# A four-layer transformer program: new DRAM layout and load order in the attention of layers 0 and 3, and top-4 routing by eight maxima

## What was changed

**Weights.** The attention's eight weights move to tiles of the layer. In layer 0 they are loaded in `setup`, behind the constants and ahead of the clearing of xg; in layer 3 in `route_slots`, behind the routing's own loads. Three semaphores replace one, so that an engine waits for what it reads.

**Layout.** `qk_rows` becomes (q or k, head, part, channel, token) with three parts, one of them a second copy of hi. A stack's even or odd heads are then one transfer of 48 rows, four for a stack and not 12. A piece is stored with three transfers and not two.

**Order.** Pieces go (chunk, half, q or k) and not (chunk, q or k, half), so that a half needs two pieces and waits only for these. SP loads the first half of batch 0 after two pieces, and in the loop stores two pieces, loads, stores two, loads.

**Banks.** Pieces 0 to 2 go to three other banks of PSUM, which are still free, so PE need not wait until `pj` has been read.

**Routing.** One `max` of each tile gives its eight largest keys; the mask is what is above the fourth, and of those equal to it the first ones. Positions come out of a second `max` over position+1 at the chosen experts, and the weights from three operations over 4E elements. The four choices of a token are thereby in another order, which only swaps equal sums.

```diff
 def load_all(nc, sp, x_dram, const, blank, prefetch):
+            for to, of, done in prefetch:
+                sync.dma_start(to, of).then_inc(done, 16)
             sync.wait_ge(loaded, 16 * (1 + len(CONSTS)))
...
+                def eight_best(to, of):
+                    for t in range(NT):
+                        nc.vector.max(to[:, t, :], of[:, t, :]).then_inc(chain, 1)
+                    ch.count += NT
+                    dve.wait_ge(chain, ch.count)
+                def choose():
+                    eight_best(best, key)
+                    last = wide(best[:, :, K - 1:K], E)
+                    ch.link(nc.vector.tensor_tensor(above[:, :, :], key[:, :, :], last, ALU.is_gt))
+                    ch.link(nc.vector.tensor_tensor(eq[:, :, :], key[:, :, :], last, ALU.is_equal))
+                    ch.link(nc.vector.tensor_tensor_scan(over..., within..., eq..., 0.0, ALU.mult, ALU.add))
+                    ch.link(nc.vector.tensor_reduce(m1[:, :, 0], above[:, :, :], AX_X, ALU.add))
+                    ch.link(nc.vector.tensor_scalar(m1[:, :, 0], m1[:, :, 0], -1.0, float(K), ALU.mult, ALU.add))
+                    ch.link(nc.vector.tensor_tensor(over[:, :, :], over[:, :, :], wide(m1, E), ALU.is_le))
+                    ch.link(nc.vector.tensor_tensor(eq[:, :, :], eq[:, :, :], over[:, :, :], ALU.mult))
+                    ch.link(nc.vector.tensor_tensor(sel[:, :, :], above[:, :, :], eq[:, :, :], ALU.add))
...
-                take_best(key, hot, sel, E)
+                choose()
...
-                for j in range(K):
-                    ch.link(nc.vector.tensor_tensor(eq[:, :, :], hot[j][:, :, :], pos[:, :, :], ALU.mult))
-                    ch.link(nc.vector.tensor_reduce(where[:, :, j], eq[:, :, :], AX_X, ALU.add))
+                ch.link(nc.vector.scalar_tensor_tensor(out=key[:, :, :], in0=pos[:, :, :], scalar=1.0, in1=sel[:, :, :],
+                                                       op0=ALU.add, op1=ALU.mult))
+                eight_best(placed, key)
+                ch.link(nc.vector.tensor_scalar(where[:, :, :], placed[:, :, 0:K], -1.0, None, ALU.add))
...
-                for j in range(K):
-                    ch.link(nc.vector.tensor_tensor(eq[:, :, :], hot[j][:, :, :], ex[:, :, :], ALU.mult))
-                    ch.link(nc.vector.tensor_reduce(wt[:, :, j], eq[:, :, :], AX_X, ALU.add))
+                each = [P, NT, K, E]
+                ch.link(nc.vector.tensor_tensor(hot[:, :, :, :], key...broadcast_to(each), placed...broadcast_to(each), ALU.is_equal))
+                ch.link(nc.vector.tensor_tensor(hot[:, :, :, :], hot[:, :, :, :], ex...broadcast_to(each), ALU.mult))
+                ch.link(nc.vector.tensor_reduce(wt..., hot..., AX_X, ALU.add))
...
+        first_banks = [ppT[0][:, :], ppT[1][:, :], pend[:, :, :].rearrange("p t d -> p (t d)")]
-        PIECES = [(c, n, k) for c in range(NC) for n in range(2) for k in range(KD)]
+        PIECES = [(c, n, k) for c in range(NC) for k in range(KD) for n in range(2)]
...
                 def store(i):
+                    heads = slice(HC * k, HC * (k + 1))
+                        for part in parts:
+                            sync.dma_start(qk_rows[n, heads, part, :, c * CHUNK:(c + 1) * CHUNK],
+                                           tiles[i % 2][:, :].bitcast(F32)).then_inc(out[i % 4], 16)
                 def load(b, half):
+                    for i in (2 * half, 2 * half + 1):
+                        sync.wait_ge(hi_out[i], 32 * (c + 1))
+                        sync.wait_ge(lo_out[i], 16 * (c + 1))
                     after(sync, s_done, HS * b + HC * (half - 1))
+                    for n in range(2):
                         for odd in range(2):
+                            rows = qk_rows[n, HC * half + odd:HC * (half + 1):2, :, :, b * SEQ:(b + 1) * SEQ]
+                            sync.dma_start(stack[n][half][64 * odd:64 * odd + ST, :, :].bitcast(F32),
+                                           rows.rearrange("a j d t -> (j d) a t")).then_inc(stacked[half], 16)
+                store(0); store(1); load(0, 0); store(2); store(3)
                 for c in range(NC):
-                    load(2 * c, 0)
                     load(2 * c, 1)
                     load(2 * c + 1, 0)
                     if c + 1 < NC:
-                        for i in range(4 * c + 4, 4 * c + 8):
-                            store(i)
+                        store(4 * c + 4); store(4 * c + 5)
                     load(2 * c + 1, 1)
+                    if c + 1 < NC:
+                        store(4 * c + 6); store(4 * c + 7)
+                        load(2 * c + 2, 0)
```

More of the change, by code:

```diff
@@ L232, in route_slots @@
         eq = sp.sb("eq", [P, NT, E])
-        hot = [sp.sb(f"hot{j}", [P, NT, E]) for j in range(K)]
+        hot = sp.sb("hot", [P, NT, K, E])
+        above = sp.sb("above", [P, NT, E])
+        within = sp.sb("within", [P, NT, E])
+        best = sp.sb("best", [P, NT, 8])
+        placed = sp.sb("placed", [P, NT, 8])
         tot = sp.sb("tot", [P, E, NT])
@@ L275, in _ @@
                     sync.dma_start(bias[:, :], bias_dram[0, :].partition_broadcast(P)).then_inc(w_in, 16)
+                for to, of, loaded in prefetch:
+                    sync.dma_start(to, of).then_inc(loaded, 16)
                 if cleared:
@@ L1136, with small_weights, attention_small @@
 VS = P + DH
-def attention_small(nc, name, const, xT, w, scale, qk_rows, send, resident=()):
+def small_weights(kept, w):
+    tiles = {n: kept.sb(n, [P, KD, D]) for n in ("wq", "wk", "wv", "wo")}
+    tiles |= {n: kept.sb(n, [P, KD]) for n in ("bq", "bk")}
+    tiles |= {n: kept.sb(n, [P, D]) for n in ("bv", "bo")}
+    loads = []
+    for loaded, names in ((kept.sem("qk_in"), ("wq", "bq", "wk", "bk")), (kept.sem("v_in"), ("wv", "bv")),
+                          (kept.sem("o_in"), ("wo", "bo"))):
+        for n in names:
+            if n in ("bv", "bo"):
+                loads.append((tiles[n][:, :], w[n][0, :].partition_broadcast(P), loaded))
+            elif n in ("bq", "bk"):
+                loads.append((tiles[n][:, :], w[n], loaded))
+            else:
+                loads.append((tiles[n][:, :, :], w[n], loaded))
+        tiles[names[0] + "_in"] = (loaded, 16 * len(names))
+    return tiles, loads
+def attention_small(nc, name, const, xT, wts, scale, qk_rows, send, resident=()):
     NH = NB * HS
@@ L1148, in attention_small @@
         sp = Space(nc, ctx, name)
[L1149 to L1152, removed]
+        bias = [wts["bq"], wts["bk"]]
+        bvb, bob = wts["bv"], wts["bo"]
         hi = [sp.sb(f"hi{i}", [P, CHUNK], F32R) for i in range(2)]
@@ L1173, in attention_small @@
         lo_ready = sp.sem("lo_ready")
-        hi_out = [sp.sem(f"hi_out{i}") for i in range(2)]
-        lo_out = [sp.sem(f"lo_out{i}") for i in range(2)]
+        hi_out = [sp.sem(f"hi_out{i}") for i in range(4)]
+        lo_out = [sp.sem(f"lo_out{i}") for i in range(4)]
         stacked = [sp.sem(f"stacked{i}") for i in range(2)]
@@ L1203, in piece_at, with piece_bank @@
             return 4 * c + left // 3 if left % 3 == 0 and left < 12 and 0 <= c < NC else None
+        def piece_bank(i):
+            return first_banks[i] if i < len(first_banks) else pj[:, :]
         def batch_at(slot, ahead):
@@ L1245, in _ @@
+                            sync.dma_start(stack[n][half][64 * odd:64 * odd + ST, :, :].bitcast(F32),
+                                           rows.rearrange("a j d t -> (j d) a t")).then_inc(stacked[half], 16)
+                store(0)
+                store(1)
+                load(0, 0)
+                store(2)
+                store(3)
                 for c in range(NC):
-                    load(2 * c, 0)
                     load(2 * c, 1)
@@ L2171, in program @@
             w_loaded = kept.sem("w_loaded")
+            wts, w_loads = small_weights(kept, {k: a["L0_" + k] for k in SMALL})
             with ExitStack() as first:
```

88 lines of the change are left out of this document (51 added, 37 removed).

## What the kernel has to compute

```python
xn = _layernorm(x)                                    # each layer
Q = (X @ Wq.T + bq).reshape(B, S, 16, 16) * scale     # layers 0 and 3: 16 heads of 16
K = (X @ Wk.T + bk).reshape(B, S, 16, 16) * scale
V = (X @ Wv.T + bv).reshape(B, S, 16, 16)
scores = where(causal, einsum('bqhd,bkhd->bhqk', Q, K), -inf)
out = einsum('bhqk,bkhd->bqhd', softmax(scores), V).reshape(B, S, D) @ Wo.T + bo
...
scores = softmax(xt @ Wg.T)                           # routing: E = 16 (layer 0), 32 (2), 64 (3)
topi = top_k(masked, 4)[1]                            # four experts for each token
weights = take_along_axis(scores, topi)
```

## Baseline

| what | value |
|---|---|
| runs | 2875.21, 2876.47, 2864.63 us; median 2875.21 us |
| profiled execution | 2868.05 us, its span on the core 2866.2 us |
| PE, DVE, ACT, POOL busy | 77%, 48%, 45%, 33% of the span |
| mean granted TensorE clock | 0.884 of full speed |
| routing, first logits to the last DVE operation | 43 to 93 us (layer 0), 1754 to 1818 us (layer 2), 2278 to 2367 us (layer 3) |
| attention, first transfer of weights to the next stage's first | 94 to 410 us (layer 0), 2368 to 2680 us (layer 3) |

### One profiled run, no edit

The page is one execution under the profiler, slowest core; times in us unless marked ns, Lnnn a source line. Parts: engine busy times, 40 slices in busy tenths (PEclk is TensorE's granted clock), DMA queues, the critical chain, the costliest instruction groups (busy, mean ns, idle before and its releaser), DMA issues. The chain is left out here.

```text
span 2866.2 us, 39016 instructions
## 1 busy us (share of the span) xinstructions
PE 2219.9 (77%) x10912; PEld 1713.4 (60%) x10912; DVE 1375.3 (48%) x4424; ACT 1283.4 (45%) x4054; POOL 940.0 (33%) x1039
## 2 busy tenths in 40 slices
PE   3389999997479999999998984466993306999777
PEld 2267776655247777777787762355882204777666
DVE  3445542225347666766674234653334384555234
ACT  1155553331256666676674121373771103556321
POOL 0266650007144333333340000450005204667235
PEclk9899999998689999999999985787996557999898
DMA  5353323324200000000000100510553103222354
GB/s 215 133 183 104 104 72 93 94 84 132 105 1 1 1 1 1 1 1 1 1 1 26 46 31 2 241 72 18 160 160 100 42 0 110 86 77 72 126 175 134
DMA packets 135697, 215.32 MB, mean 75 GB/s; under 512 B 24814, under 2 KB 105158, under 8 KB 133840
## 3 DMA queue, kind: packets, MB, share of 16 engines
q1 hardware_dynamic: 117072, 168.95, 17.7%
q0 software_dynamic: 18432, 44.05, 4.9%
HBM read 137.44 MB, written 81.79 MB: 76 GB/s over the span
## 5 line engine op out<-in xcount | busy, mean ns | idle before, releaser
L1266 POOL TENSOR_TENSOR a_s<-a_s,a_rinv 128x128 f32<-128x128 f32 (+1 forms) x512 | 245.6, 507 | 189.0 <-DVE a_rinv L1428 185.5
L1373 ACT ACTIVATE a_s<-a_s,a_nmax 128x128 f32<-128x128 f32 (+1 forms) x512 | 227.0, 446 | 120.4 <-DVE a_nmax L1421 120.4
L1421 DVE CUSTOM_DVE_ANT_0 a_s<-a_ring,all_cmask 128x128 f32<-128x128 f32 (+1 forms) x512 | 161.9, 354 | 206.7 <-PE a_ring L1306 206.7
L851 POOL DMA_INDIRECT f_yg<-y,l_slot x128 | 126.5, 988 | 377.6 <-issue 361.6
L1808 POOL TENSOR_TENSOR a_rcos<-a_qk,a_cos 128x1280 f32<-128x1280 f32 x32 | 92.9, 2904 | 399.6 <-ACT a_qk L1982 399.6
L211 POOL DMA_INDIRECT xg<-all_xn,l_slot_d x192 | 194.5, 1013 | 38.8 <-issue 38.8
L2083 DVE CUSTOM_DVE_ANT_0 a_s<-a_pS,all_cmask 128x128 f32<-128x128 f32 (+1 forms) x256 | 81.4, 356 | 211.7 <-PE a_pS L1889 211.5
L605 DVE TENSOR_TENSOR e_hid<-e_gate,e_pG 128x128 f32<-128x128 f32 (+1 forms) x192 | 59.4, 309 | 234.9 <-ACT e_gate L580 234.9
L1324 PE MATMUL a_pv<-a_pT,a_v 128*128 128x256 f32 x512 | 163.2, 402 | 0.7
L494 POOL DMA_INDIRECT e_yg<-y,l_slot x64 | 61.5, 961 | 270.7 <-SPq L468 250.9
L1312 PE MATMUL a_ppT<-all_ident,a_s 128*128 128x128 f32 x768 | 147.9, 304 | 0.0
(11 more groups left out here) (282 smaller groups left out, 6051.3 us busy)
## 6 DMA issues: line engine op xcount, KB each, us to landing
e_xs<-xg SPq DMA_DIRECT2D x176, 128.0 KB, 2.2
y<-e_ys SPq DMA_DIRECT2D x176, 128.0 KB, 1.7
l_wres<-in_L_resident SPq DMA_DIRECT2D x3, 4224.0 KB
xg<-blank_zeros SPq DMA_DIRECT2D x4, 3072.0 KB, 19.2
a_qs<-qk_rows SPq DMA_DIRECT2D x192, 64.0 KB
a_ks<-qk_rows SPq DMA_DIRECT2D x192, 64.0 KB
s_w<-in_L_bank SPq DMA_DIRECT2D x32, 384.0 KB, 4.2
l0e_wres<-in_L_resident SPq DMA_DIRECT2D x4, 2432.0 KB
```

The costliest lines, as they stand in the source:

```text
L851: nc.gpsimd.indirect_dma_start(out=yg[i % GR][:, :], out_offset=None, in_=y, in_offset=bass.IndirectOffsetOnAxis(ap=slot[:, t, j:j + 1], a ...
L1266: last = nc.gpsimd.tensor_tensor(rows, rows, rinv[:, H % RING, t:t + 1].broadcast_to([P, hi_ - lo_]), ALU.mult)
L1373: last = nc.scalar.activation(s[:, j, lo_:hi_], s[:, j, lo_:hi_], ACT.Exp, scale=-1.0, bias=nmax[:, j, t:t + 1], accum_out=rsum[:, j, t:t ...
L1421: last = nc.vector.tensor_tensor_reduce(s[:, j, lo_:hi_], ring[H % 2][:, lo_:hi_], const["cmask"][:, lo_:hi_], op0=ALU.add, scale=-scale, ...
```

## Expected

Bounds: DVE alone in routing, a serial chain at the attention's start, then PE with waits for loads. Terms -42.3 + 3.4 - 11.2 - 6.3 - 39.5 = -95.9 took 2868 to 2772 us; range 2745 to 2812.

## On the chip

Run time went down by 3.4%.

| | before | after |
|---|---|---|
| median of runs | 2871.45 us (2864.63 to 2876.47, 4 runs) | 2772.26 us (2767.2 to 2782.48, 4 runs) |
| profiled execution, its span | 2868.05, 2866.2 us | 2782.48, 2780.6 us |
| mean granted clock | 0.884 | 0.889 |

The ratio is 0.9661, 95% interval [0.9624, 0.9697]. Forecast was 2772 us. The median before has one run more than the table ahead of the prediction. The profiled execution of the changed kernel is the slowest of its four runs, so its stages show 85.6 us less span, where the medians differ by 99.

A forecast was written before the change was run, and what follows sets the result against it.

The forecast's parts named there:

- Routing: Routing on DVE in layers 0, 2 and 3: fewer operations save 7.7, 12.6 and 22.0 us, together 42.3.
- Weights ahead: Attention weights loaded during routing: free in layer 3, but delaying PE's logits in layer 0 by 3.4 us.
- Start of the attention: Head of the attention in layers 0 and 3: earlier stores, loads and scores save 6.3 and 11.2 us.
- the slow case: Attention start: stores of 8 outermost rows get half the engines; first load +15.6, scores +20.6; chance 0.45.
- Layer 0's expert weights: Layer 0's attention: the 10 MB go out at +30.6 in place of +36.9, saving 6.3 us.
- the wait of 6.66 stays: Layer 0's attention: PE's 6.66 us wait for batch 1's load behind the expert weights is unchanged.
- Steady waits: Attention's steady part: six waits (18.2 us) and the half-clock heads behind them (21.3) go, saving 39.5 us.
- the waits come back elsewhere: Rival, steady part: half-engine transfers delay later loads, so PE waits as often as before; 2812 us, chance 0.09.
- `max` near 5.33 a group: Rival, routing: each group of 16 costs as much as the long row, 22 us more, 2794; chance 0.07.
- 48-row load on few engines: Rival, attention loads: the stack's load gets under three engines, making the kernel slower, about 2950 us; chance 0.03.
- stretch at half clock past the first dozen heads: Sign, attention: no stretch of PE at granted clock 0.50 was to remain beyond that point.

The follow-up runs named there:

- e7: The kernel before with the new routing function and nothing else; 2831.71 us, ratio 0.9843 to the kernel before.
- e1: The changed kernel with part placed inside channel in the DRAM rows, so a store is 128 rows; 2758.41 us, ratio 0.9578 to the kernel before.
- e2: The changed kernel with layer 0's four expert-weight transfers issued one by one, each behind a stack's load; 2762.18 us, ratio 0.9587 to the kernel before.
- e9: The changed kernel with the old rows back: two parts, stores of 128 rows, twelve transfers a stack; 2764.24 us, ratio 0.9610 to the kernel before.
- e4: The changed kernel with SP's old loop order, four stores ahead of the odd batch's second load; 2836.16 us, ratio 0.9847 to the kernel before.
- e8: The changed kernel with full-width stores of 128 rows and SP's old loop order together; 2789.28 us, ratio 0.9696 to the kernel before.

## Afterwards

### Why the prediction was right, step by step

The median lies 0.3 us from the forecast. That is luck: the ratio is known to about 10 us to either side, and the terms, by the stages, miss by up to 3 us each. What was right is the mechanism of every term but the expert weights of layer 0, and the size of the larger ones.

**Routing** came out within 0.2 us in each layer, the `max` groups at the interpolated 1.3, 1.6 and 2.1 us, the wide operations at 4.43 for 4.5.

**Weights ahead** was mis-sized: +1.6, not +3.4. The step took the 1.28 MB at full rate with nothing beside them; about half of that time was hidden, and no run shows where. In layer 3, taken as free, the weights cost about half a microsecond: its routing is 22.3 us shorter in e7 and 21.8 here.

**Start of the attention** held in the slow case that was chosen: first load +15.7 (15.6) in layer 3, first scores +21.6 and +21.9 (20.6), the second half's load +28.9 (28.9) in layer 3. In layer 0 these two loads go out at +16.4 and +31.1. The load itself takes 5.6 and 5.9 us from its issue to the scores and not 5.0. The choice, worth 16.8 us in the two layers, hung on how many engines eight outermost rows can use, and the DMA view and e1 show that it is half.

**Layer 0's expert weights**: the step "the wait of 6.66 stays" was wrong. The start of the stage and the issue in the change:

```profile
88.98 3.90 DVE L1508 MEMSET a_v<- 128x4608 f32 x1 [2.36 <-issue]
```

```profile
120.86 2.19 SPq L1306 DMA_DIRECT2D l0e_wres<-in_L_resident  x4
```

With the start 1.04 us ahead of the memset they go out at +32.9 and not at +30.6 (before +36.9), 4.0 us earlier than before. But PE now begins its first sixteen heads 11.2 us earlier in the stage and stands before batch 1 at 141.55, +53.6, where it stood at +63.5. The load reaches it at +66.9 (before +70.1). So this term is -3.2, not -6.3, and the time won at the start reappears as a longer wait, 13.31 us. Spreading the weights (e2) takes that wait away.

**Steady waits**: all six are gone, in e9 too, so it is the order that removes them. Both attentions together gave 51.9 of the 57.0 us forecast; 3.1 of the rest is the term above, and the other two are the heads behind that wait. The change, and below the kernel before, at the third head after it:

```profile
165.85 0.32 PE L1368 MATMUL a_ring<-a_ks,a_qs 48*128 48x128 f32 x1
```

```profile
173.09 0.33 PE L1305 MATMUL a_ring<-a_ks,a_qs 48*128 48x128 f32 x1
```

From the end of the wait these three heads take 11.0 us (from 154.86), where they took 8.7 (from 164.35). What stayed out of the sum is that half-width stores more than double the waits which the old order has (e4, e8): the mechanism of the rival "the waits come back elsewhere" is there, only the new order has the margin for it.

The other rivals did not come: no `max` near 5.33 a group, no 48-row load on few engines (in the DMA view of the change the load that ends the gap reaches a tenth of 9, 310 GB/s, in its second slice). No stretch at half clock past the first dozen heads was forecast; that was wrong for three heads behind the long wait.

The four-transfer layout, which gives the change its name, is the one part that earns nothing as written: it saves issues and pays more than that in stores on half the engines (e9 against the change, and e1).

### What to carry to other kernels

Of a new DRAM layout look at both sides: a load was made four transfers of 48 rows, and the store of the same tensor fell to 8 outermost rows and half the rate; putting the small dimension inside kept both at full width. When a start is shortened, ask what the earlier work reaches next: here a large transfer that had not moved as far took back what was won, until it was cut up between the small loads. Two parts of a change can hide each other's cost, so undo each one with the other in place and without it.

### What had not been expected

- The price of the order depends on the width: the same reordering of SP's list is worth 31 us with stores of 128 rows and 63 with stores of 8, by the stages.
- Sixteen `max` without waits between take 159, 176 and 209 ns each over 16, 32 and 64 elements; that is 50 ns for 48 elements, with some 140 ns that do not depend on the length (worked out from the three rows).
- Heads behind a 13 us wait take 2.83 us (154.86, 157.69, 160.53) at a granted clock of 0.51 and go back to 1.55 by 165.85, as behind a wait of 3 us. What follows the long wait is no dearer than what follows those.
